# Codes 0 to 2 in the queue of the inputs, key rows ahead of the key stores, and scores from each key tile's first tokens on

**Profiler page.** How to read it: one execution, slowest core, us unless ns; L and a number is a source line. 1 busy time by engine, 2 the same in 40 slices (tenths; PEclk the granted TensorE clock), 3 DMA queues, 4 the chain that set the end, 5 groups by cost and what they waited for, 6 DMA issues and landing times.

```text
span 185.7 us, 2625 instructions; the slowest of 8 cores (178.5 to 185.7 us)
## 1 busy us (share of the span) xinstructions
PE 129.5 (70%) x1006; PEld 70.2 (38%) x1006; DVE 126.2 (68%) x156; ACT 116.6 (63%) x135; POOL 31.9 (17%) x58
## 2 busy tenths in 40 slices
PE   0099995008990999699949964628999996445780
PEld 0096494002330546355735542113444473121220
DVE  0005107765995689999998358799377888999713
ACT  2026039980600588939995799969749789999000
POOL 4002102401440000260424221203121101110000
PEclk9999999855555559966995897555899999999576
DMA  7899994756989900099888625626506433333001
GB/s 134 229 326 296 201 278 152 147 145 163 178 188 345 363 18 0 15 295 291 295 329 328 273 62 181 232 94 217 235 2 226 113 113 120 113 113 113 0 0 56
DMA packets 10429, 32.38 MB, mean 174 GB/s; under 512 B 1520, under 2 KB 2480, under 8 KB 10192
## 3 DMA queue, kind: packets, MB, share of 16 engines
q0 software_dynamic: 6704, 23.99, 39.9%
q1 hardware_dynamic: 3712, 8.22, 17.8%
HBM read 30.15 MB, written 1.44 MB: 170 GB/s over the span
## 4 chain that ended last, share of the span: by engine, by line
PE 37%; DMA 22%; DVE 19%; ACT 9%; issue 8%; SPq 2%; POOL 1%; DVEq 0%; ACTq 0%
PE ps L808 15%; DMA xT_sb<-xT 7%; DMA w_all<-codes 6%; DMA q_stack<-neg_max 6%; ACT ring L352 6%; DVE ring L501 4%; PE ps L723 4%; PE ps L687 4%; PE ps L768 4%; DMA k_stack<-k_parts 4%; DVE w_all L513 4%; PE ps L832 3%; DVE row_max L591 3%; DVE w_all L507 3%; PE ps L741 3%
## 5 line engine op out<-in xcount | busy, mean ns | idle before, releaser
L352 ACT ACTIVATE ring<-w_all 128x1024 f32<-128x1024 f32 (+1 forms) x63 | 63.3, 1051 | 28.7 <-DMA w_all<-codes 25.5
L444 ACT ACTIVATE probs<-ps 128x1024 f32<-128x1024 f32 (+1 forms) x24 | 20.8, 881 | 18.2 <-PE ps L723 18.0
L501 DVE SCALAR_TENSOR_TENSOR ring<-ring 128x1024 f32<-128x1024 f32 x21 | 25.6, 1218 | 8.3 <-ACT ring L352 8.3
L496 DVE TENSOR_SCALAR w_all<-w_all 128x1024 f32<-128x1024 int32 x21 | 14.6, 696 | 23.4 <-ACT ring L352 23.4
L808 PE MATMUL ps<-w_all,x1T 128*128 128x512 f32 (+1 forms) x64 | 27.3, 585 | 2.9 <-ACT x1T L467 2.9
L323 POOL DMA_DIRECT2D scales_sb<-scales x21 | 12.4, 589 | 84.3 <-DVE w_all L513 84.3
L507 DVE SCALAR_TENSOR_TENSOR w_all<-ring 128x1024 f32<-128x1024 f32 x21 | 25.6, 1218 | 1.8 <-ACT ring L352 1.7
L591 DVE TENSOR_REDUCE row_max<-ps 128x1 f32<-128x1024 f32 (+2 forms) x24 | 22.4, 947 | 5.6 <-PE ps L693 5.4
L513 DVE SCALAR_TENSOR_TENSOR w_all<-w_all,scales_sb 128x1024 f32<-128x1024 f32 x21 | 25.4, 1216 | 0.0
L832 PE MATMUL ps<-w_all,hidT 128*128 128x512 f32 x28 | 16.1, 712 | 9.3 <-DVE w_all L513 9.3
L687 PE MATMUL ps<-k_stack,q_stack 111*128 111x512 bf16 (+1 forms) x32 | 13.7, 479 | 12.1 <-DMA k_stack<-k_parts 12.1
(11 more groups left out here) (62 smaller groups left out, 109.8 us busy)
## 6 DMA issues: line engine op xcount, KB each, us to landing
w_all<-codes POOLq DMA_DIRECT2D x21, 512.0 KB, 7.3
scales_sb<-scales POOLq DMA_DIRECT2D x21, 512.0 KB, 5.0
xT_sb<-xT SPq DMA_DIRECT2D x4, 512.0 KB, 13.8
wq_sb<-wq SPq DMA_DIRECT2D x1, 1024.0 KB, 8.2
wo_sb<-wo POOLq DMA_DIRECT2D x1, 1024.0 KB, 11.9
k_scr<-k_parts SPq DMA_DIRECT2D x3, 256.0 KB
wkv_sb<-wkv SPq DMA_DIRECT2D x1, 512.0 KB, 11.5
k_stack<-rows SPq DMA_DIRECT2D x1, 512.0 KB, 19.6
```

The costliest lines, as they stand in the source:

```text
L352: act.activation(of, source, ACT.Prelu, bias=b, scale=a, alpha=alpha).then_inc(term_d, 1)
L444: act.activation(probs[:, g % 2, ROUND_AT[i]:ROUND_AT[i] + ROUND_N[i]], ps[:, bank:bank + 2, :].rearrange("p a n -> p (a n)")[:, 0:ROUND_N ...
L496: dve.tensor_scalar(clipped(n), codes(n), CLIP[0], CLIP[1], ALU.max, ALU.min).then_inc(clip_d, 1)
L501: dve.scalar_tensor_tensor(slot(n, "inner"), slot(n, "falling"), FALLING_CAP, slot(n, "inner"), ALU.max, ALU.add).then_inc(step_d, 1)
```

**Timings so far.**

| what | value |
|---|---|
| time, median of 3 | 187.09 us |
| profiled execution: its time / span of its slowest core | 187.47 / 185.7 us |
| spans of the 8 cores | 178.5 to 185.7 us |
| mean granted TensorE clock, slowest core / others | 0.798 / 0.809 to 0.851 |
| busy: TensorE, VectorE, ScalarE | 129.5, 126.2, 116.6 us (70, 68, 63%) |
| moved by DMA | 32.38 MB, mean 174 GB/s |
| VectorE busy in 30-40, 40-50, 50-60, 70-100 us | 8.1, 6.5, 8.1 and 29.2 us |
| ScalarE busy in 10-20, 20-30, 30-40, 40-50, 50-60 us | 4.3, 3.6, 10.0, 3.2, 0.8 us |
| DMA share in 10-20, 20-30, 30-40, 40-50 us | 0.99, 0.97, 0.60, 0.76 |

**Computes.**

```python
# x (1, 1024, 512), H = 32 heads of HD = 16, G = 8 key groups, REP = 4 heads a group, M = 1792
q = jnp.dot(x, Wq).reshape(b, t, H, HD).transpose(0, 2, 1, 3)
kv = jnp.dot(x, Wkv).reshape(b, t, G, 2, HD).transpose(2, 3, 0, 1, 4)
k, v = (kv[:, 0], kv[:, 1])            # each group's k, v serve REP heads
scores = jnp.einsum('bhqd,bhkd->bhqk', q, k)
scores = jnp.where(causal[None, None], -jnp.inf, scores)
weights = jax.nn.softmax(scores * (1.0 / HD ** 0.5), axis=-1)
ctx = jnp.einsum('bhqk,bhkd->bhqd', weights, v).transpose(0, 2, 1, 3).reshape(b, t, d)
x = _layernorm(x + jnp.dot(ctx, Wo) + bo)
# gate, up (M, 512) and down (512, M) are 4-bit codes, with one scale for every 64 values
w = NF4_CODE[q.reshape(-1)].reshape(-1, 64) * absmax[:, None]     # for each of the three
h = jax.nn.silu(jnp.einsum('bsh,mh->bsm', x, Wg)) * jnp.einsum('bsh,mh->bsm', x, Wu)
x = _layernorm(x + jnp.einsum('bsm,hm->bsh', h, Wd))
```

**Change tried.** Codes 0, 1 and 2 are loaded from SyncE's queue, between the inputs, and no longer from GpSimd's; codes 3 to 6 wait for earlier events. SyncE issues the copies of the first two groups' key parts into k_stack, ahead of the stores of the key parts to HBM. A key tile's scores begin at the queries of its own tokens (steps of 64 columns a tile, 2304 columns a group, where it was steps of 128 for two tiles and 2560 columns); SUB is 16 and REP 4. The tables that place the weights' terms and steps are written anew.

```diff
--- before.py
+++ after.py
@@ -83,7 +83,7 @@
         hid = at("hid", 136, [P, 2, SLAB], F32)
         hidT = at("hidT", 140, [P, MJ, TOK], F32)
         v_ones = at("v_ones", 160, [P, KT, G, 32], F32)
-        PCOLS = 2 * REP * sum(BLK * (NBLK - b) for b in range(NBLK))
+        PCOLS = sum(QC - REP * SUB * kt for kt in range(KT))
         probs = at("probs", 168, [P, 2, PCOLS], F32)
         k_parts = at("k_parts", 168, [P, 3, T], BF16)
         q_parts = at("q_parts", 174, [P, 3, QC], BF16)
@@ -217,21 +217,28 @@
 
 
         ROUNDS = [[(0, 0, 0), (1, 1, 0)],
-                  [(2, 0, 0), (6, 0, 384), (3, 1, 0), (7, 1, 384)],
+                  [(2, 0, 0), (6, 0, 384), (3, 1, 0), (7, 1, 320)],
                   [(4, 0, 0), (5, 0, 256)]]
-        ROUND_AT = [0, 1024, 2048]
-        ROUND_N = [1024, 1024, 512]
+        ROUND_N = [960, 896, 448]
+        ROUND_AT = [sum(ROUND_N[:i]) for i in range(3)]
 
         def n_of(kt):
-            return QC - P * (kt // 2)
+
+            return QC - REP * SUB * kt
 
         @block.sync
         def _(sp):
+            def load_codes(n):
+                sp.dma_start(codes(n), t["codes"][n, :, :]).then_inc(codes_in[n], 16)
+
+            load_codes(0)
             sp.dma_start(xTo[:], t["xTo"]).then_inc(xTo_in, 16)
             sp.dma_start(wq[:], t["wq"]).then_inc(wq_in, 16)
+            load_codes(1)
             sp.dma_start(wkv[:], t["wkv"]).then_inc(wkv_in, 16)
             for kc in range(KC):
                 sp.dma_start(xT[:, kc, :], t["xT"][kc * P:(kc + 1) * P, :]).then_inc(x_in[kc], 16)
+            load_codes(2)
             sp.dma_start(k_stack[STACK:STACK_ALL, :, :].bitcast(U16),
                          t["rows"][:, 0:T].unsqueeze(1).to_broadcast([XROWS, G, T])).then_inc(rows_in, 16)
             sp.dma_start(q_stack[STACK:STACK_ALL, :, :].bitcast(U16),
@@ -249,8 +256,14 @@
                 row += copies * HD
             for part in range(3):
                 sp.dma_start(t["q_scr"][part, :, :, :].rearrange("d g n -> g d n"), q_parts[:, part, :]).then_inc(q_stored, 16)
-            for part, done in enumerate((part_h, part_m, part_l)):
+            row = STACK
+            for done, parts in ((part_h, 1), (part_m, 2), (part_l, 3)):
                 sp.wait_ge(done, 3)
+                row -= parts * HD
+                for g in range(SEC_G):
+                    sp.dma_start(k_stack[row:row + parts * HD, g, :],
+                                 k_parts[g * HD:(g + 1) * HD, 0:parts, :]).then_inc(k_in[0], 16)
+            for part in range(3):
                 sp.dma_start(t["k_scr"][:, part, :, :].rearrange("d g n -> g d n"), k_parts[:, part, :]).then_inc(k_stored, 16)
 
             def load_queries(s):
@@ -294,28 +307,18 @@
         def _(pool):
             def load_codes(n):
 
-                if n in (1, 2, 3):
-                    pool.wait_ge(x_in[(0, 2, 3)[n - 1]], 16)
-                elif n == 4:
+                if n in (3, 4):
+                    pool.wait_ge(x_in[KC - 1], 16)
+                elif n == 5:
+                    pool.wait_ge(part_l, 3)
+                elif n == 6:
                     pool.wait_ge(k_in[0], 16 * STACK_DMAS[0])
-                elif 4 < n < AHEAD:
-                    pool.wait_ge(k_in[1], 16 * STACK_DMAS[1])
                 elif n >= AHEAD:
                     made(pool, n - AHEAD, "rising")
                 if n >= 14:
                     pool.wait_ge(v_proj, 2)
                 pool.dma_start(codes(n), t["codes"][n, :, :]).then_inc(codes_in[n], 16)
 
-            def place_keys():
-
-                row = STACK
-                for done, parts in ((part_h, 1), (part_m, 2), (part_l, 3)):
-                    pool.wait_ge(done, 3)
-                    row -= parts * HD
-                    for g in range(SEC_G):
-                        pool.dma_start(k_stack[row:row + parts * HD, g, :],
-                                       k_parts[g * HD:(g + 1) * HD, 0:parts, :]).then_inc(k_in[0], 16)
-
             def load_scales(n):
 
                 if n >= NSCALE:
@@ -324,14 +327,11 @@
                                t["scales"][n, :, :].unsqueeze(0).to_broadcast([BLOCK, 2, B])).then_inc(scales_in[n % NSCALE], 16)
 
             AHEAD = 7
-            load_codes(0)
             pool.memset(eps[:], EPS).then_inc(consts, 1)
             pool.memset(v_ones[:, :, :, HD:32], 1.0).then_inc(consts, 1)
             ready = 0
-            for n in range(1, NB):
+            for n in range(3, NB):
                 load_codes(n)
-                if n == 3:
-                    place_keys()
                 if n == 10:
                     pool.dma_start(x1[:], t["x_own"]).then_inc(xo_in, 16)
                     pool.dma_start(bo[:], t["bo"].rearrange("(a n) -> a n", a=1).to_broadcast([P, D])).then_inc(xo_in, 16)
@@ -717,8 +717,8 @@
                     n = n_of(kt)
                     bank = slots("s", k) + a
 
-                    cut, rows = (P, STACK_ALL) if kt % 2 else (P // 2, STACK_LOW)
-                    for a0, a1, depth in ((0, cut, rows), (cut, n, STACKM)):
+                    cut = REP * SUB
+                    for a0, a1, depth in ((0, cut, STACK_LOW), (cut, n, STACKM)):
                         if a0 < a1:
                             mm = pe.matmul(ps[:, bank, col + a0:col + a1], k_stack[0:depth, g, kt * P:(kt + 1) * P],
                                            q_stack[0:depth, g, QC - n + a0:QC - n + a1], start=True, stop=True)
@@ -834,16 +834,16 @@
             mm.then_inc(down_s, 1)
 
 
-ACT_TERMS = (3, 0, 4, 0, 1, 0, 0, 1, 9, 0, 0, 2, 1, 1, 2, 2, 0, 0, 1, 1, 2, 0, 0, 0, 0, 2, 0, 0, 1, 0, 2, 1, 1, 0, 1, 4,
-             4, 3, 4, 4, 3, 2, 3, 1, 2, 1, 15)
-
-DVE_STEPS = (2, 0, 3, 0, 1, 0, 4, 0, 0, 0, 0, 0, 0, 0, 0, 0, 0, 0, 0, 1, 0, 0, 2, 1, 1, 1, 1, 0, 1, 1, 1, 1, 1, 1, 3, 11,
-             4, 10, 5, 5, 3, 20)
+ACT_TERMS = (5, 2, 0, 0, 0, 0, 0, 3, 13, 1, 1, 1, 2, 1, 1, 0, 0, 2, 2, 0, 0, 1, 0, 0, 0, 1, 0, 1, 0, 0, 2, 1, 0, 0, 2, 3,
+             5, 3, 3, 3, 3, 2, 3, 1, 2, 0, 14)
+
+DVE_STEPS = (4, 1, 0, 0, 0, 0, 8, 0, 0, 0, 0, 0, 1, 0, 0, 0, 0, 0, 0, 2, 0, 0, 1, 2, 1, 1, 1, 0, 1, 1, 1, 1, 1, 1, 3, 9,
+             4, 10, 4, 5, 2, 19)
 
 MAX_ROUNDS = (12, 1, 1, 1, 1, 1, 1, 1, 1, 1, 1, 1, 1, 0, 0, 0, 0, 0, 0, 0, 0, 0, 0, 0)
 
 
-SCALED_AFTER = (0, 0, 0, 0, 2, 2, 2, 1, 1, 1, 1, 1, 1, 1, 1, 1, 1, 1, 1, 1, 2)
+SCALED_AFTER = (0, 0, 0, 0, 0, 2, 2, 2, 2, 1, 1, 1, 1, 1, 1, 1, 1, 1, 1, 1, 2)
 
 SCALES_WITH = (0, 0, 0, 0, 0, 1, 1, 1, 1, 1, 1, 1, 1, 1, 1, 1, 1, 1, 1, 1, 6)
 
```

**Estimate beforehand.** The prediction took a chain of events, not a full engine, to bound the kernel up to the first scores. It summed 4.5 + 1 + 1 = 6.5 us to 180.6 us, with a range of 176.5 to 185.0 us.

**Effect.** The edit saved 5.5% of the run time.

The kernel takes 177.39 us, the median of four runs (175.5 to 178.86), where it took 187.22 us (186.03 to 188.11): a ratio of 0.945, with a 95% interval of 0.932 to 0.958. The change saves about 9.8 us. The median span of the undisturbed cores is 182.2 us before (82 spans, from the executions of the kernel before beside the experiments) and 173.1 us after (32 spans).

The account below looks back on a forecast made before the run.

Parts of the forecast that it names:

- The split of the keys: Ahead of attention on ScalarE: with no weights' terms before them and early codes, the splits begin some 7 us earlier.
- What is left of it at the first transpose: At max round 6, ahead of the first transpose of maxima: 4.5 us counted, the round starting near 44.3 us.
- three things that would eat it: Before the first transpose: section 1's keys queue behind key rows, codes 3 to 5 share engines, VectorE has three more steps.
- The forecast's way to a slower kernel: Key rows land no earlier than 42 us, VectorE held two more steps: 189 us; slower by over 1%, chance 0.05.
- attention counted as bound by work: In attention: fewer score columns save at most 1.7 us, VectorE almost full from 70 to 100 us; 1 us counted.
- The end: From the last product of gate and up to the down matmuls: 19 VectorE steps left of 20, 1 us.

**Why the forecast had the direction and missed a third of the gain.**

The main cause of the 9.8 us is two waits for DMA taken off the chain. The larger: the new tables move the weights' scaling, and with it 2 MB of loads, away from the load of the last maxima, and the stretch from the last maximum to the last product with v goes from 22.1 to 17.4 us. The smaller: the early codes let the keys be split 6.1 us sooner, of which 3.3 us are left at the last maximum. The median span of the cores with a mean granted clock above 0.79, over all executions of a kernel, says the same of the whole: 182.2 us before; 179.6 us with the change but the tables of before; 174.7 us when, under those tables, the loads are also held until the maxima have landed; 173.1 us with the whole change. That is 2.6 us for the early codes, 4.9 us for the loads out of the way, and 1.6 us for the rest of the tables. Under the new tables, the loads put back beside the maxima cost 2.4 us (175.5 us). The narrower columns (182.0 us when put alone into the kernel before) and the place of the key rows (172.2 us with GpSimd issuing them again) add nothing to it.

**The split of the keys.** It was forecast some 7 us sooner, because it stood behind terms that waited for late codes. It came 6.1 us sooner (30.1 to 24.0 us). With the old tables and the new queue it came at 24.1 us, so the early codes are enough to free it, whatever the order of the terms; whether the new order alone would do was not tried.

**What is left of it at the first transpose.** Forecast was 4.5 us, and 3.8 us came; 3.2 us are left at score round 0. These sizes are no surer than 1.5 us: with only the columns changed, the last maximum came 1.5 us sooner than before, by a front that was the same. The first max matmul came 5.8 us sooner, so most of the loss lies behind it. The forecast named three things that would eat it. VectorE's additional steps did: on core 0 the first max matmul is at 34.5 us and the first maximum at 38.2 us. With the old tables, which have ten steps there for thirteen, the transpose came 1.1 us sooner (44.7 for 45.8 us). The keys of the third and later groups (section 1), which the forecast put behind the key rows in SyncE's queue and took as what starts max round 6, held it on one core of eight only, and before the change the round had waited under 1 us for them. That codes 3 to 5 share the DMA engines was not isolated. The order of the key rows was harmless: with GpSimd issuing them again, the first max matmul started 1.5 us sooner, with the first transpose where it was and the time the same (177.5 us). The forecast's way to a slower kernel, key rows that land no earlier than at 42 us behind all that SyncE issues ahead of them, did not come: the first max matmul is at 36.2 us.

**The step that failed: attention counted as bound by work.** The forecast took VectorE, almost full from 70 to 100 us, as the limit that doesn't change, and gave the whole of attention 1 us, for the columns. The columns are worth nothing there (put alone into the kernel before: a ratio of 1.0004, 0.995 to 1.006), and the stretch from the last maximum to the last product with v, where VectorE is not the limit, lost 4.7 of its 22.1 us. That stretch was bound by a small load: three rows of maxima, 6 KB, beside two pairs of scales and codes, 2 MB, started at most 3 us earlier. Score round 18, the first that needs those rows, waited 5.48 us for them on core 0 and 2.37 us or more on every core, where after the change no core waits over 1.41 us. The chain of the kernel before had the wait on it, a load of the maxima of 4.84 us at 93 us (core 3); it was read over, since the diff doesn't touch that load. The tables do: VectorE's scaling steps release GpSimd's loads, and moved earlier they released two pairs 6.6 to 3.8 us ahead of the maxima's load. Two experiments bear this out from both sides. With the new tables and the loads held back until the maxima were being written, the stretch grew from 17.4 to 20.7 us and the time from 177.4 to 182.3 and 182.7 us (two executions). With the old tables and the loads held until the maxima had landed, it fell from 22.5 to 17.4 us. That the first reached 20.7 us and not 22.5 us wasn't explained: only three large loads started beside the maxima there (0.6 us ahead to 0.4 us behind), where it was four, all of them ahead. The order of terms and steps itself is worth little in this stretch: under the old order and with the loads held it is 17.4 us, by either way of taking the median, for 16.5 us core by core after.

**The clock.** It was no term of the forecast. Before, behind waits of 2.37 to 5.48 us, TensorE slowed on all eight cores: the seven matmuls of score round 19 took 1.03 us; with the same columns in the kernel after, where no such wait stands, they took 0.63 us (0.70 us on four cores at a lower clock). On six of the cores the four of round 18 were slow already (1.01 to 1.04 us), on two not yet (0.62 us). On core 0 the granted clock is 0.84 from 98 to 110 us, a mix of the levels of 1.2 and 2.4 GHz, where on core 7 after it is 1.00 from 93 to 102 us. The Trainium skill says in "TensorE: Matmul & The Clock Gate", Part 1, What's actually happening, that the slow state is the default and activity releases it; the traces agree, with TensorE idle for 5.48 us ahead of the slow matmuls of core 0. The wait is thus paid twice, once as a wait and once in the matmuls behind it.

**The end.** One step fewer behind the last product of gate and up was counted as 1 us, and this came: the last scaling follows that product by 18.9 us, for 19.9 us (medians). Not counted were another 1.0 us, since the last down matmuls run at a higher clock (granted clock 1.00 for 0.62, and 3.69 us for 5.97 us for 8 of them, on the slowest cores; why, was not tested), and the 1.6 us given back ahead of the gate matmuls (from the layer norm's addition to the first gate matmul 8.5 us, for 6.9 us), where the new tables put an addition of 1.22 us ahead of the clip that ScalarE needs; with the tables of before in the kernel after it is 6.9 us again.

In sum, the forecast had 6.5 us. By the medians up to the last down matmul it was 3.3 at the last maximum, 4.7 to the last product with v, 0.3 to the layer norm, 1.6 given back ahead of gate, 0.5 in gate and up, 1.0 for the steps at the end and 1.0 for the down matmuls: 9.2 us. The time, 177.4 us, lay in the range of 176.5 to 185.0 us, near its fast end. That it lies there is owed to the width of the range: the largest piece of the gain came by a mechanism that the forecast didn't have.

**What to carry to other kernels.**

Look on the chain for small loads that an engine waits for, and ask what releases the large loads beside them: a table that only reorders one engine's work may move megabytes onto or off such a load. One such load is left here: score round 0 still waits 3.2 to 4.5 us for the first section's maxima, and on core 0 six large loads of 512 KB start 5.2 to 2.6 us ahead of them; holding those back was not tried. A share of busy time near full over 30 us says nothing of the last rounds behind it; read the limit of each piece of a stage from the wait that ends last there. And where work is moved ahead of an event, look at what each engine must finish before its own part in that event.

**What the runs showed of the hardware.**

- The same load of 6 KB (three transfers of 2 KB) took 1.83 us from its last issue to its landing on a core where the large loads behind it were held until it had landed and the last one ahead of it had started 2.9 us before it. It took 4.84 and 8.06 us on cores 3 and 0 of the kernel before, with 2 MB started 3.0 to 0.4 us ahead; 7.00 us on core 0 with 1.5 MB started 0.6 us ahead to 0.4 us behind; and still 4.37 us on core 7 of the kernel after, with 2 MB started 6.6 to 3.8 us ahead and more 2.5 us behind.
- The Trainium skill, in "DMA: Bandwidth & Descriptors", Anatomy of one DMA, puts the fixed cost of a transfer, issued by GpSimd, at about 2.0 us; the quiet load of 1.83 us, issued by SyncE, is near it. The Trainium skill says in "DMA: Bandwidth & Descriptors", Queues, rings and completion order, that each DMA engine takes turns between its queues packet by packet. Here a load on SyncE's queue was even so held up for some 6 us (8.06 for 1.83 us) beside loads on GpSimd's.
- Behind a wait of 2.2 to 5.5 us for the maxima (the kernel before, the columns alone, the tables of before, the loads put beside), the seven matmuls of the next score round were slow on all 32 cores: 1.03 us with the old columns, 0.75 to 0.93 us with the new. Behind waits of 0 to 1.41 us (the kernel after, and the old tables with the loads held) they took 0.58 us on all 16.
- Six transfers that took GpSimd 3.1 us to issue before took SyncE 4.0 us on core 5 after the change, and 7.6 us on core 7, one of them 3.0 us.
